# Graph network, layer 0: another order of the five units of a block, and own units cut by columns

## The chip, the cores and the metric

The kernel runs on one core of a Trainium2 chip. The metric is the device time of one execution in microseconds (us). Engines are named as in the profile: PE is TensorE's matmul (PEld its weight load), DVE is VectorE, ACT is ScalarE, POOL is GpSimd, SP is SyncE, which only issues DMAs here.

## The reference, cut to what matters

There are 50,000 nodes with 64 features and 100,000 directed edges: 25,000 drawn ones, the same reversed, and one loop for each node. The edge list is sorted by destination. Layer 0, which is all that the change touches, is

```python
h = relu(layernorm(x))
m = concat(h[src], h[dst])                       # one row for each edge, 128 wide
m = softplus(softplus(m @ W0 + b0) @ W1 + b1) @ W2 + b2
x = x + segment_sum(m, src)
```

Layer 1 takes the layer norm of the new x, sums over neighbours, and runs two small matrix products with a batch norm.

## The kernel before, in words

The program has a survey of the edges, a preparation stage (layer norm of x, written to a table in DRAM), `edges0` (layer 0), `edges1` (layer 1) and a finish. All of the change lies in `edges0`. It walks over 49 blocks of 1024 nodes (`BLOCKS`). The work of a block is five units. The two "own" units hold the loop edges of the block's nodes, 512 each. The three "far" units (0, 1, 2) hold 384 places each for the edges to other nodes.

A unit goes through this chain. Layer 1 of the network on PE (`layer1_own`, line 1017, for own units; for far ones `turn_rows`, lines 1001 and 1006, builds the input in PSUM from gathered rows, ACT's `take_in`, line 1113, copies it to SBUF, and `layer1`, line 1028, multiplies). Then softplus on ACT as an exponential (`exp`, line 1121) and a logarithm (`ln`, line 1128). Then `layer2` on PE (line 1037), exponential and logarithm again, and `layer3` on PE (line 1052 for own units, straight into the node sums in PSUM; line 1057 for far units, into a buffer). A far unit's result then goes through DVE: `add_bias` (line 867), `second` (line 878) and `third` (line 886) split it into three bf16 parts, and PE's `merge` (lines 1072 and 1075) multiplies these with one-hot matrices (`one_hot`, line 856) into the node sums. `dst_hots` (line 898) makes the one-hot matrices that `turn_rows` needs from the tile `local`.

When the last far unit of a block is merged, DVE's `add_sums` (line 921) adds the node sums to x and gives `total`. From there the layer norm of the new x runs in small steps, spread over the next two blocks: `sum_columns` (928), `mean_of_sum` (932), `centre` (936) on DVE, `square` (1142) on ACT, `variance` (942) on DVE, `log_variance` and `invert` (1146, 1152) on ACT, `normalise` (947) and `add_h1` (953) on DVE. ACT's `neighbours` (1135) copies a few columns of the node sums.

Every engine's instructions stand in an order that is written out by hand: for each of the five places of a block a list of (lag, step), where the lag says how many blocks back the step works. Engines meet by counting semaphores. On PE the order at the five places is: layer 1 of both own units, layer 2 of far 2, layer 3 of far 1, merge of far 0 (the three of the block before); layer 2 of own 0, layer 3 of far 2, merge of far 1, `turn_rows` of far 0; layer 2 of own 1, layer 1 of far 0, `turn_rows` of far 1, layer 3 of own 0, merge of far 2; layer 1 of far 1, layer 2 of far 0, `turn_rows` of far 2, layer 3 of own 1; layer 1 of far 2, layer 2 of far 1, layer 3 of far 0.

SP has one queue for the loads and stores of `edges0`. For each u it issues, in this order, `load_rows` (block u), `load_cols` (u), `load_local` (u), `store_h1` (u - 4), `store_x1` (u - 4) and `load_x` (u - 1). Each waits for its semaphore where it stands, and what is behind it waits too. `load_cols` fills the only buffer of own columns, and so waits until layer 1 of the block before has read it:

```python
wait_from(sp, pre1_done, NU * (b - 1) + UNITS.index(("own", 1)) + 1, passed_sp)
```

`store_x1` of a block sends `total` to DRAM. There are two buffers of `total`, so `add_sums` of block b waits until the store of block b - 2 has landed:

```python
dve.wait_ge(merged, GK * (b + 1))
dve.wait_ge(x_ready, b + 1)
wait_from(dve, x1_stored[q], 16 * turn)
```

Of the kernel before, what the change touches and what calls it, by code (L numbers as in the profile page):

```python
# [5 lines left out]
F32 = mybir.dt.float32  # L6
# [66 lines left out]
def gnn_program(nc, x, src, dst, w0, b0, w1, b1, w2, b2, g_w1, g_b1, g_w2, g_b2, gamma, beta, out):  # L73
    N, D = x.shape
# [35 lines left out]
    with ExitStack() as ctx:  # L110
# [61 lines left out]

        banks = [ctx.enter_context(nc.psum_tensor(f"bank{i}", [128, 512], F32)) for i in range(4)]
        node_sums = [ctx.enter_context(nc.psum_tensor(f"node_sums{i}", [128, 1024], F32)) for i in range(2)]
# [524 lines left out]

        UNITS = (("own", 0), ("own", 1), ("far", 0), ("far", 1), ("far", 2))  # L700
        NU = len(UNITS)
# [3 lines left out]
        def edges0(h0_cols):  # L705

            LAG = 2
            with ExitStack() as ph:
                def t(n, shape, k, dt=F32):
# [34 lines left out]
                     "var_done", "log_done", "rstd_done", "normed_done", "x1_ready"))  # L744
                ps_in, ps_1, ps_2, ps_raw = banks[0:4]

# [27 lines left out]
                with nc.Block("edges0") as block:  # L774
# [66 lines left out]
                    def _(dve):  # L841
# [109 lines left out]
                        def add_h1(b, q, turn):  # L951
# [3 lines left out]

                        before = [[(LAG, dst_hots(0))], [(LAG, dst_hots(1))], [(LAG, one_hot(0)), (LAG + 1, bias_x), (LAG, dst_hots(2))],
                                  [(LAG, one_hot(1)), (LAG + 1, add_sums)],
                                  [(LAG, one_hot(2)), (LAG + 1, mean_of_sum), (LAG, marks)]]
                        behind = [[(LAG + 2, variance)], [(LAG + 2, normalise)], [(LAG + 2, add_h1)],
                                  [(LAG + 1, sum_columns)], [(LAG + 1, centre), (0, indices)]]  # L960
                        stages = []
# [14 lines left out]
                    def _(pe):  # L976
                        M, T = nc.tensor.matmul, nc.tensor.transpose

                        def turn_rows(i):
                            k = UNITS[i][1]  # L980

                            def body(b, q, turn):
# [3 lines left out]
                                wait_from(pe, in_ready, GK * b + k)  # L986
                                wait_from(pe, exp1_done, NU * b + UNITS.index(("own", 1)) + 1)
                                halves = ([], [])
# [21 lines left out]

                        def layer1_own(b, q, turn):
                            wait_from(pe, exp1_done, NU * b)
                            wait_from(pe, in_ready, GK * b)
                            pe.wait_ge(cols_loaded, 16 * (b + 1))
                            for k, to in enumerate((ps_1, ps_in)):
                                half = slice(k * D, (k + 1) * D)
                                M(to[:, 0:TW], w0_own[half, :], own_cols[half, :],
                                  start=True, stop=True).then_inc(pre1_done, 1)

# [20 lines left out]
                        def layer3(i):  # L1040
                            kind, k = UNITS[i]

                            def body(b, q, turn):
                                pe.wait_ge(h2_ready, NU * b + i + 1)
                                at = slot_of(i, q)
                                if kind == "own":
                                    if k == 0:
                                        wait_from(pe, total_ready, b - 1)
                                        wait_from(pe, neighbours_ready, b - 1)
                                    for j in range(HALF):  # L1050
                                        to = sub_at(2 * j + k)
                                        last = M(node_sums[q][:, to:to + D], h2[at][:, j * P:(j + 1) * P], w2_s[:, :],
                                                 start=(k == 0 and j % (HALF // 2) == 0), stop=False, skip_group_check=True)
# [28 lines left out]
                        def order(i, unit):  # L1082
                            out = [(1, layer2(unit(1)))]
                            if i == 0:
                                out.insert(0, (0, layer1_own))
                            elif i == 2:
                                out.append((0, layer1(i)))
                            elif is_far(i):
                                out.insert(0, (0, layer1(i)))
                            if is_far(unit(-1)) and i != 1:  # L1090
                                out.append((-1, turn_rows(unit(-1))))
                            out.append((2, layer3(unit(2))))
                            if is_far(unit(3)):
                                out.append((3, merge(UNITS[unit(3)][1])))
                            if i == 1:
                                out.append((-1, turn_rows(unit(-1))))
                            return out
# [3 lines left out]
                    def _(act):  # L1101
# [14 lines left out]
                        def exp(i, psum, b_s, pre, read, to, done):  # L1116
                            def body(b, q, turn):
                                act.wait_ge(pre, NU * b + i + 1)
                                wait_from(act, read, NU * b + i - 1)
                                w, at = width(i), slot_of(i, q)  # L1120
                                A(to[at][:, 0:w], psum[:, 0:w], ACT.Exp, bias=b_s[:, :]).then_inc(done, 1)  # L1121
                            return body
# [31 lines left out]
                        def order(i, unit):  # L1154
                            p = unit(1)
                            out = [(0, exp(i, ps_in if UNITS[i] == ("own", 1) else ps_1, b0_s, pre1_done, pre2_done, h1, exp1_done)),
                                   (1, exp(p, ps_2, b1_s, pre2_done, raw_done, h2, exp2_done))]
# [12 lines left out]
                            return out  # L1170
# [1001 lines left out]
```

## Time and profile before

| what | value |
|---|---|
| three runs | 1749.52, 1752.1, 1753.69 us (median 1752.1) |
| profiled execution, its own time | 1748.86 us |
| its span, first to last instruction | 1745.8 us |
| mean granted TensorE clock over the span | 0.908 |
| busy share PE, PEld, DVE, ACT, POOL | 77%, 57%, 62%, 54%, 57% |

The table is to be read with care, as the shares are means over stages with different limits. In the profile's 40 slices, slices 7 to 24 (each 43.6 us) are `edges0`: PE stands at nine tenths there and the granted clock at full. Layer 1 comes behind it, with PE at six to seven tenths.

### The profile page before, as it was taken

How to read it: one execution, taken by the hardware profiler on the slowest of the kernel's cores; microseconds unless marked ns; L12 is line 12 of the kernel's file. 1: busy time of each engine (PE TensorE's matmuls, PEld its weight loads, DVE VectorE, ACT ScalarE, POOL GpSimd, SP SyncE). 2: the span in 40 equal slices, each digit the busy share in tenths (PEclk: the TensorE clock that was granted, in tenths of full speed). 3: DMA queues.
4: the chain of work that ended last, by engine and by line, in shares of the span. 5: the costliest groups of instructions: out<-in, count | busy, mean ns of one | idle time of the engine just before them, and what ended most of it. 6: DMA issues, size and time to landing. Idle time of an engine off the chain costs nothing. (4 is left out here: it accounts for less than half of the span.)

```text
span 1745.8 us, 38415 instructions
## 1 busy us (share of the span) xinstructions
PE 1352.4 (77%) x10949; PEld 993.5 (57%) x10949; DVE 1077.9 (62%) x3555; ACT 948.8 (54%) x2310; POOL 997.1 (57%) x1004
## 2 busy tenths in 40 slices
PE   0266659999999999999999997467667776666756
PEld 0255537777777777777777775344444444444434
DVE  8899936666666766666676666344444444444344
ACT  0499957777777777777777775012222111222245
POOL 2588845545455454545545451777777777777500
PEclk9999999999999999999999999678788788788865
DMA  1477644455554555555555553333333333333168
GB/s 38 113 169 165 155 113 124 117 146 132 132 148 121 148 121 142 136 128 143 124 147 126 137 141 80 90 68 69 75 69 69 62 74 68 69 75 68 25 197 297
DMA packets 436064, 201.68 MB, mean 116 GB/s; under 512 B 382679, under 2 KB 408804, under 8 KB 435960
## 3 DMA queue, kind: packets, MB, share of 16 engines
q1 hardware_dynamic: 341174, 141.54, 31.6%
q0 software_dynamic: 28224, 32.57, 10.1%
q10 hardware_dynamic: 66562, 26.11, 5.6%
q8 instruction: 73, 1.20, 0.3%
q14 instruction: 31, 0.25, 0.0%
HBM read 131.49 MB, written 55.79 MB: 107 GB/s over the span
## 5 line engine op out<-in xcount | busy, mean ns | idle before, releaser
L833 POOL DMA_INDIRECT fast_gathered<-h_table,fast_gather_i x441 | 420.2, 953 | 415.4 <-PE bank L1001 220.2
L1229 POOL DMA_INDIRECT fast_gathered<-h_neighbours_table,far_src x441 | 420.6, 954 | 167.9 <-issue 134.1
L1121 ACT ACTIVATE fast_h<-bank,b_s 128x384 f32<-128x384 f32 (+1 forms) x490 | 299.2, 621 | 150.5 <-PE bank L1028 113.1
L1290 PE MATMUL node_sums<-twice,fast_self_rows 128*64 128x128 f32 x784 | 126.3, 393 | 195.8 <-DMA fast_gathered<-h_neighbours_table,far_src 179.3
L1128 ACT ACTIVATE fast_h<-fast_h 128x384 f32<-128x384 f32 (+1 forms) x490 | 263.8, 558 | 0.0
L1037 PE MATMUL bank<-fast_h,w_s 128*128 128x384 f32 (+1 forms) x490 | 235.7, 563 | 28.1 <-ACT fast_h L1128 28.0
L1321 ACT ACTIVATE fast_z_in<-node_sums 128x512 f32<-128x512 f32 x49 | 29.3, 597 | 419.3 <-PE node_sums L1296 419.3
L1290 PEld LDWEIGHTS node_sums<-twice,fast_self_rows 128*64 128x64 f32 x784 | 108.3, 203 | 233.9 <-issue 209.1
L1296 PE MATMUL node_sums<-fast_hot,fast_gathered 128*64 128x256 f32 (+1 forms) x980 | 213.4, 442 | 0.0
L1275 DVE BATCH_NORM_STATS2 z_stats<-z_t (+1 forms) x48 | 33.3, 694 | 289.6 <-ACT z_t L1332 289.6
L1296 PEld LDWEIGHTS node_sums<-fast_hot,fast_gathered 128*64 128x64 f32 x980 | 140.8, 184 | 60.8 <-issue 35.9
L867 DVE TENSOR_TENSOR fast_message<-bank,b_s 128x192 f32<-128x192 f32 x147 | 52.6, 358 | 194.0 <-PE bank L1057 194.0
L1006 PE MATMUL bank<-fast_dst_hot,fast_own_rows 128*64 128x128 f32 x1568 | 161.1, 278 | 0.0
L1001 PE MATMUL bank<-ident,fast_gathered 128*64 128x128 f32 x882 | 152.5, 282 | 0.0
L1057 PEld LDWEIGHTS bank<-w_s,fast_h 128*128 128x128 f32 x882 | 121.5, 191 | 49.5 <-ACT fast_h L1128 12.1
L1240 DVE TENSOR_SCALAR fast_hot<-iota_row,from_sub 128x256 f32<-128x256 f32 (+1 forms) x441 | 127.4, 364 | 16.9 <-PE node_sums L1296 12.3
L551 POOL TENSOR_TENSOR prep_spread<-prep_tile_hot,prep_raw 128x459 f16<-128x459 f16 x49 | 94.3, 1924 | 65.4 <-DVE prep_tile_hot L572 64.1
L1006 PEld LDWEIGHTS bank<-fast_dst_hot,fast_own_rows 128*64 128x64 f32 x1568 | 125.5, 137 | 10.2 <-issue 1.5
L1037 PEld LDWEIGHTS bank<-fast_h,w_s 128*128 128x128 f32 x490 | 77.6, 190 | 83.4 <-ACT fast_h L1128 72.3
L1057 PE MATMUL bank<-w_s,fast_h 128*128 128x64 f32 x882 | 114.4, 266 | 0.5 <-ACT fast_h L1128 0.5
L898 DVE TENSOR_SCALAR fast_dst_hot<-fast_local,node_col 128x384 f32<-128x384 f32 x294 | 109.1, 412 | 7.7 <-DMA fast_local<-local_rows 7.7
L1001 PEld LDWEIGHTS bank<-ident,fast_gathered 128*64 128x64 f32 x882 | 96.9, 137 | 26.7 <-issue 26.7
(242 smaller groups left out, 2918.7 us busy)
## 6 DMA issues: line engine op xcount, KB each, us to landing
fast_local<-local_rows SPq DMA_DIRECT2D x49, 576.0 KB
h_neighbours_table<-fast_h_rows SPq DMA_DIRECT2D x49, 320.0 KB, 6.1
fast_self_rows<-h_neighbours_table SPq DMA_DIRECT2D x49, 320.0 KB, 3.1
h_table<-prep_normed ACTq DMA_DIRECT2D x49, 256.0 KB, 2.7
fast_own_rows<-h_table SPq DMA_DIRECT2D x49, 256.0 KB
fast_own_cols<-h_cols SPq DMA_DIRECT2D x49, 256.0 KB
x_plus_h<-fast_total SPq DMA_DIRECT2D x49, 256.0 KB
prep_xin<-in_x SPq DMA_DIRECT2D x48, 256.0 KB
```

The source lines that it names most:

```text
L833: pool.indirect_dma_start(gathered[slot][:, j * D:(j + 1) * D], None, h0_t, bass.IndirectOffsetOnAxis(ap=gather_i[q][:, n:n + 1], axis=0))\
L898: last = V.tensor_scalar(dst_hot[q][:, (2 * n + w) * FW:(2 * n + w + 1) * FW], local[q][:, n * FW:(n + 1) * FW], node_col[:, w:w + 1], Non ...
L1001: last = M(to, gathered[q * GK + k][:, j * D:(j + 1) * D], ident[:, :], start=True, stop=True)
L1006: last = M(to, own_rows[q][:, sub * D:(sub + 1) * D], dst_hot[q][:, at:at + P], start=(sub == lo), stop=(sub == hi - 1))
L1037: M(ps_2[:, 0:w], w1_s[:, :], h1[at][:, 0:w], start=True, stop=True).then_inc(pre2_done, 1)
L1057: last = M(ps_raw[:, j * D:(j + 1) * D], h2[at][:, j * P:(j + 1) * P], w2_s[:, :], start=True, stop=True)
L1121: A(to[at][:, 0:w], psum[:, 0:w], ACT.Exp, bias=b_s[:, :]).then_inc(done, 1)
L1128: A(to[at][:, 0:w], to[at][:, 0:w], ACT.Ln, bias=1.0).then_inc(done, 1)
L1229: pool.indirect_dma_start(gathered[q][:, c * MW:(c + 1) * MW], None, h1_t, bass.IndirectOffsetOnAxis(ap=far_src[:, tile:tile + 1], axis=0))\
L1240: last = V.tensor_scalar(hot[q % 2][:, c * HW:c * HW + (hi - lo) * P], iota_row[:, (lo - c + 1) * P:(hi - c + 1) * P], from_sub[:, bass.ds ...
L1290: nc.tensor.matmul(banks[6 + q % 2][h * D:(h + 1) * D, k * P:(k + 1) * P], self_rows[q][:, at:at + D], twice[:, :], start=(k == 0), stop=F ...
L1296: last = nc.tensor.matmul(banks[6 + q % 2][h * D:(h + 1) * D, (a - h * HALF) * P:(z - h * HALF) * P], gathered[q][:, c * MW:c * MW + D], h ...
```

## The change: what it does

The five units of a block now go own 0, far 0, own 1, far 1, far 2. An own unit no longer takes all 512 columns of one partition half of the block's columns. It takes half of the columns (256) of both partition halves, so each own unit is two matmuls of 256 columns that write into two PSUM banks, and its exponential reads both banks in one instruction. The far units' layer 1 and the rows that `turn_rows` builds use the same two banks in turn. The PE, ACT and DVE orders are rewritten for the new sequence. `load_cols`, its wait and the order of SP's queue are untouched; the place of own 1 in `UNITS`, from which the wait's number comes, changes from 1 to 2.

On PE the five places now read: layer 1 of own 0, layer 2 of far 2, layer 3 of far 1 (both of the block before), `turn_rows` of far 0; layer 2 of own 0, layer 1 of far 0, layer 3 of far 2, merge of far 1 (both of the block before); layer 1 of own 1, layer 2 of far 0, layer 3 of own 0, merge of far 2 (of the block before), `turn_rows` of far 1; layer 2 of own 1, layer 1 of far 1, `turn_rows` of far 2, layer 3 of far 0; layer 1 of far 2, layer 2 of far 1, layer 3 of own 1, merge of far 0.

```diff
-        UNITS = (("own", 0), ("own", 1), ("far", 0), ("far", 1), ("far", 2))
+        UNITS = (("own", 0), ("far", 0), ("own", 1), ("far", 1), ("far", 2))
...
-                ps_in, ps_1, ps_2, ps_raw = banks[0:4]
+                ps_1, ps_in, ps_2, ps_raw = banks[0:4]
+                ps_own = bank_pairs[0][:, :].rearrange("p (a w) -> p a w", a=2)[:, :, 0:TW // 2]
...
-                        before = [[(LAG, dst_hots(0))], [(LAG, dst_hots(1))], [(LAG, one_hot(0)), (LAG + 1, bias_x), (LAG, dst_hots(2))],
-                                  [(LAG, one_hot(1)), (LAG + 1, add_sums)],
-                                  [(LAG, one_hot(2)), (LAG + 1, mean_of_sum), (LAG, marks)]]
-                        behind = [[(LAG + 2, variance)], [(LAG + 2, normalise)], [(LAG + 2, add_h1)],
-                                  [(LAG + 1, sum_columns)], [(LAG + 1, centre), (0, indices)]]
+                        before = [[(LAG, dst_hots(1))], [(LAG, dst_hots(2)), (LAG + 1, bias_x)],
+                                  [(LAG, one_hot(0)), (LAG, marks)], [(LAG, one_hot(1)), (LAG + 1, add_sums)],
+                                  [(LAG - 1, dst_hots(0)), (LAG, one_hot(2)), (LAG + 1, mean_of_sum)]]
+                        behind = [[], [(LAG + 2, variance)], [(LAG + 2, normalise)],
+                                  [(LAG + 2, add_h1), (LAG + 1, sum_columns)], [(LAG + 1, centre), (0, indices)]]
...
-                                wait_from(pe, exp1_done, NU * b + UNITS.index(("own", 1)) + 1)
+                                if not is_far(i - 1):
+                                    pe.wait_ge(exp1_done, NU * b + i)
...
-                            for k, to in enumerate((ps_1, ps_in)):
-                                half = slice(k * D, (k + 1) * D)
-                                M(to[:, 0:TW], w0_own[half, :], own_cols[half, :],
-                                  start=True, stop=True).then_inc(pre1_done, 1)
...
+                                for h in range(2):
+                                    last = M(ps_own[:, h, :], w0_own[h * D:(h + 1) * D, :],
+                                             own_cols[h * D:(h + 1) * D, k * TW // 2:(k + 1) * TW // 2],
+                                             start=True, stop=True)
+                                last.then_inc(pre1_done, 1)
...
-                            if i == 0:
-                                out.insert(0, (0, layer1_own))
-                            elif i == 2:
-                                out.append((0, layer1(i)))
-                            elif is_far(i):
-                                out.insert(0, (0, layer1(i)))
-                            if is_far(unit(-1)) and i != 1:
+                            out.insert(0 if i in (0, 2, 4) else 1, (0, layer1(i) if is_far(i) else layer1_own(i)))
+                            if i == 3:
                                 out.append((-1, turn_rows(unit(-1))))
                             out.append((2, layer3(unit(2))))
                             if is_far(unit(3)):
                                 out.append((3, merge(UNITS[unit(3)][1])))
-                            if i == 1:
+                            if i in (0, 2):
                                 out.append((-1, turn_rows(unit(-1))))
...
-                            if i == 0:
-                                out.append((NU * 2, square))
+                            if i == 1:
+                                out.append((NU * 2 + 1, square))
                             out.append((0, ln(i, exp1_done, h1, h1_ready)))
                             if is_far(unit(-1)):
                                 out.append((-1, take_in(unit(-1))))
                             out.append((1, ln(p, exp2_done, h2, h2_ready)))
-                            if i == 0:
-                                out.append((NU * 2, log_variance))
                             if i == 1:
-                                out.insert(2, (NU * 2 + 1, invert))
+                                out.append((NU * 2 + 1, log_variance))
+                            if i == 2:
+                                out.insert(2, (NU * 2 + 2, invert))
```

## Rows read from the trace of the kernel before

**Rows 1.** Busy time by stretch: stretch, length, PE, PEld, DVE, ACT, POOL, granted clock, DMA share, GB/s.

```profile
240.00:250.00 10.00, 2.94 (x5) 1.01 (x6) 0.44 (x3) 3.18 (x4) 5.79 (x6) 1.00 0.68 175
...
500.00:600.00 100.00, 96.65 (x941) 74.15 (x940) 67.40 (x203) 76.18 (x166) 50.14 (x54) 1.00 0.54 136
...
1090.00:1100.00 10.00, 0.00 (x0) 0.00 (x0) 6.86 (x36) 0.42 (x1) 6.12 (x7) 0.50 0.72 179
```

**Rows 2.** PE in order of time, one block: start, length, operation, idle before and releaser.

```profile
505.07 0.32 PE L1006 MATMUL bank<-fast_dst_hot,fast_own_rows 128*64 128x128 f32 x1
...
506.09 1.13 PE L1037 MATMUL bank<-fast_h,w_s 128*128 128x512 f32 x2
507.05 0.59 PE L1028 MATMUL bank<-fast_in_t,w_s 128*128 128x256 f32 x2
...
507.80 0.32 PE L1006 MATMUL bank<-fast_dst_hot,fast_own_rows 128*64 128x128 f32 x1
...
516.00 1.13 PE L1017 MATMUL bank<-fast_own_cols,w_own 64*128 64x512 f32 x4
517.05 0.91 PE L1037 MATMUL bank<-fast_h,w_s 128*128 128x384 f32 x2
517.80 0.78 PE L1057 MATMUL bank<-w_s,fast_h 128*128 128x64 f32 x6
518.47 0.21 PE L1072 MATMUL node_sums<-fast_message,fast_hot 128*128 128x80 bf16 x1
...
519.75 1.13 PE L1037 MATMUL bank<-fast_h,w_s 128*128 128x512 f32 x2 [0.60 <-ACT fast_h L1128]
520.72 0.78 PE L1057 MATMUL bank<-w_s,fast_h 128*128 128x64 f32 x6
521.33 0.20 PE L1072 MATMUL node_sums<-fast_message,fast_hot 128*128 128x80 bf16 x1
...
522.03 0.32 PE L1006 MATMUL bank<-fast_dst_hot,fast_own_rows 128*64 128x128 f32 x1
```

**Rows 3.** Waits of SP's queue from 400 to 700 us: total, times, longest.

```profile
SPq L60 <- PE bank L1017: 56.9, 17, 3.4
```

**Rows 4.** SP's DMA issues in order of time: start, length of the issue, line, transfer.

```profile
517.36 0.51 SPq L784 DMA_DIRECT2D fast_own_cols<-h_cols  x1
...
519.56 0.39 SPq L812 DMA_DIRECT2D x_plus_h<-fast_total  x1
```

**Rows 5.** Line 807, the store of h1, 400 to 1000 us.

```profile
DMA to landing us min/median/max: 4.8/6.2/6.9
```

**Rows 6.** Waits of DVE in layer 0: total, times, longest.

```profile
DVE fast_total L921 <- DMA x_plus_h<-fast_total: 3.5, 2, 1.8
```

**Rows 7.** DVE in order of time: start, length, operation, idle before and releaser.

```profile
502.85 0.40 DVE L878 TENSOR_TENSOR fast_rest<-fast_message 128x240 f32<-128x240 f32 x1
503.17 0.74 DVE L898 TENSOR_SCALAR fast_dst_hot<-fast_local,node_col 128x384 f32<-128x384 f32 x2
503.82 0.35 DVE L886 TENSOR_TENSOR fast_low<-fast_rest 128x192 bf16<-128x192 f32 x1
...
507.84 0.68 DVE L953 TENSOR_TENSOR fast_total<-fast_total,fast_h_rows 128x512 f32<-128x512 f32 x1
...
510.69 0.69 DVE L921 TENSOR_TENSOR fast_total<-node_sums,fast_x_rows 128x512 f32<-128x512 f32 x1 [1.58 <-PE node_sums L1075]
511.42 0.69 DVE L928 TENSOR_REDUCE fast_mean<-fast_total 128x8 f32<-128x512 f32 x1
...
516.11 0.36 DVE L867 TENSOR_TENSOR fast_message<-bank,b_s 128x192 f32<-128x192 f32 x1 [3.16 <-PE bank L1057]
```

**Rows 8.** ACT in order of time: start, length, operation, idle before and releaser.

```profile
507.91 1.16 ACT L1121 ACTIVATE fast_h<-bank,b_s 128x384 f32<-128x384 f32 x2 [0.69 <-PE bank L1028]
508.95 0.52 ACT L1128 ACTIVATE fast_h<-fast_h 128x384 f32<-128x384 f32 x1
509.37 0.49 ACT L1113 ACTIVATE fast_in_t<-bank 128x384 f32<-128x384 f32 x1
...
518.56 0.62 ACT L1142 ACTIVATE fast_squared<-fast_centred 128x512 f32<-128x512 f32 x1
```

More of the change, by code:

```diff
@@ L171, in gnn_program @@
         dst_mark = sb("dst_mark", [128, TILES_ALL])
-        banks = [ctx.enter_context(nc.psum_tensor(f"bank{i}", [128, 512], F32)) for i in range(4)]
+        bank_pairs = [ctx.enter_context(nc.psum_tensor(f"bank_pair{i}", [128, 1024], F32)) for i in range(2)]
+        banks = [bank_pairs[i // 2][:, i % 2 * 512:(i % 2 + 1) * 512] for i in range(4)]
         node_sums = [ctx.enter_context(nc.psum_tensor(f"node_sums{i}", [128, 1024], F32)) for i in range(2)]
@@ L1009, in turn_rows, with layer1_own, body @@
                             return body
[L1011 to L1014, printed above, removed]
-                            for k, to in enumerate((ps_1, ps_in)):
-                                half = slice(k * D, (k + 1) * D)
-                                M(to[:, 0:TW], w0_own[half, :], own_cols[half, :],
-                                  start=True, stop=True).then_inc(pre1_done, 1)
+                        def layer1_own(i):
+                            k = UNITS[i][1]
+                            def body(b, q, turn):
+                                wait_from(pe, exp1_done, NU * b + i)
+                                wait_from(pe, in_ready, GK * b + k)
+                                pe.wait_ge(cols_loaded, 16 * (b + 1))
+                                for h in range(2):
[3 more added lines that the diff above has]
+                                last.then_inc(pre1_done, 1)
+                            return body
                         def layer1(i):
@@ L1050, in body @@
                                     for j in range(HALF):
-                                        to = sub_at(2 * j + k)
+                                        to = sub_at(k * HALF + j % (HALF // 2) * 2 + j // (HALF // 2))
                                         last = M(node_sums[q][:, to:to + D], h2[at][:, j * P:(j + 1) * P], w2_s[:, :],
-                                                 start=(k == 0 and j % (HALF // 2) == 0), stop=False, skip_group_check=True)
+                                                 start=(j == 0), stop=False, skip_group_check=True)
                                 else:
@@ L1120, in body @@
                                 w, at = width(i), slot_of(i, q)
-                                A(to[at][:, 0:w], psum[:, 0:w], ACT.Exp, bias=b_s[:, :]).then_inc(done, 1)
+                                if psum is ps_own:
+                                    A(to[at][:, 0:w].rearrange("p (h w) -> p h w", h=2), psum, ACT.Exp, bias=b_s[:, :])\
+                                        .then_inc(done, 1)
+                                else:
+                                    A(to[at][:, 0:w], psum[:, 0:w], ACT.Exp, bias=b_s[:, :]).then_inc(done, 1)
                             return body
@@ L1155, in order @@
                             p = unit(1)
-                            out = [(0, exp(i, ps_in if UNITS[i] == ("own", 1) else ps_1, b0_s, pre1_done, pre2_done, h1, exp1_done)),
+                            out = [(0, exp(i, ps_1 if is_far(i) else ps_own, b0_s, pre1_done, pre2_done, h1, exp1_done)),
                                    (1, exp(p, ps_2, b1_s, pre2_done, raw_done, h2, exp2_done))]
-                            if i == 0:
-                                out.append((NU * 2, square))
+                            if i == 1:
+                                out.append((NU * 2 + 1, square))
                             out.append((0, ln(i, exp1_done, h1, h1_ready)))
```

## The prediction

> **What bounds the kernel now.** I read the stretches first. In the middle of layer 0 PE is busy 96.65 of 100 us at full granted clock, with ACT at 76 and DVE at 67 [rows 1]. So PE sets the pace there, and the reader should ask what PE is still waiting for. PE's order of time answers that. One block takes 522.03 - 505.07 = 16.96 us, and in it stands one idle of 0.60 us, before layer 2 of own 0, released by ACT's logarithm [rows 2]. The rest is work: 16.36 us. Without that wait, and with everything else unchanged, layer 0 could give back at most about 0.6 us a block, 28 us in all. This is the most that a new order can win.
>
> Then I read what does not appear as a loss: SP's queue. SP stands still until PE's own layer 1 (line 1017) lets `load_cols` go, 57 us in 17 blocks [rows 3]. Only behind it are `load_local`, both stores and `load_x` issued. The x1 store leaves 519.56 - 517.36 = 2.20 us after the load of own columns [rows 4]. The reader should see that this release stands at the start of PE's block before, and that `add_sums`, which needs the x1 store landed, stands at 510.69, that is 510.69 + 16.96 = 527.65 one block on [rows 2, 7]. The store has until 10.3 us after the columns' issue. It already fails to meet that twice: two of `add_sums`' waits end with the store [rows 6].
>
> **The change part by part.** *The own units' layer 1.* Before, four matmuls of 512 columns take 517.05 - 516.00 = 1.05 us for both units [rows 2]. After, each unit has four of half the width. Layer 1 of far 0 is cut in 256 and 128 columns, and its 507.80 - 507.05 = 0.75 us equals the 517.80 - 517.05 = 0.75 us of an uncut 384 [rows 2]. So cutting costs nothing there, and I take 0.52 for each unit. The bounds are 0.52 and 1.05 (no saving from half the width); less is excluded, as the columns stay the same in number. One exponential over two banks is not in the trace; I take it like one of 512. ACT waits for others where it matters below, so nothing hangs on it.
>
> *The wait that goes.* Layer 2 of own 0 came after three steps of PE while ACT did an exponential of far 2, the square and the logarithm. After, `turn_rows` of far 0 (506.09 - 505.07 = 1.02 us) stands in between and the square has moved. So the 0.60 us go.
>
> *The waits that come on PE.* Two are late next. From the start of layer 1 of far 0 to ACT's first exponential are 507.91 - 507.05 = 0.86 us, then the pair of 384 and 512 columns takes 508.95 - 507.91 = 1.04 [rows 2, 8]. After, the square comes next (0.62, of which some 0.08 overlaps what follows), then the logarithm (0.52): layer 2 of far 0 can start at 0.86 + 1.04 + 0.54 + 0.52 = 2.96. PE's work in between is 0.75 + layer 3 of far 2 (521.33 - 520.72 = 0.61) + merge of far 1 (522.03 - 521.33 = 0.70) + 0.52 = 2.58. That is a wait of 0.38. At far 1 the same pair, the logarithm's 0.42 up to `take_in` (509.37 - 508.95) and `take_in`'s 0.49 make 2.81 before layer 1 of far 2, against 0.75 + 1.02 + 0.67 (layer 3, 518.47 - 517.80) = 2.44 of PE: 0.37 [rows 2, 8]. By PE and ACT alone a block is 16.36 + 0.75 = 17.1 us.
>
> *The wait that comes on DVE, and decides.* `load_cols` waits for own 1, and own 1 now stands in the third place of PE's block. So the whole burst of SP starts later: `load_local`, `store_h1`, `store_x1` and `load_x` are queued behind it. `add_sums` keeps its fourth place. PE's merge of far 2 stands right behind own 1, so `add_sums` would be ready within about 4 us of it; the x1 store, for which it must wait, needs far more. I follow the loop from the start of own 1:
>
> - to the issue of the columns' load: before 517.36 - 516.00 = 1.36 with 512 columns [rows 2, 4], now 0.53 less: 0.83
> - to the issue of the x1 store: 2.20 [rows 4]
> - to its landing. The page has no landing for this store. The h1 store, issued just before it in the same burst, takes 6.2 in the median, 4.8 to 6.9 [rows 5]. From above, 10.3 - 2.20 = 8.1, as `add_sums` waits for it only twice [rows 6]. I take 6.2, the nearest row, and keep 4.8 and 8.1.
> - DVE up to `third` of far 0, which is queued behind: `add_sums` 0.69, `add_bias` of far 0 0.36, `add_h1` 0.68, `sum_columns` 0.69, `second` 0.40, `dst_hots` of the next block 0.74, `third` 0.35, in sum 3.91; each begins some 0.08 before the listed end of the one before (502.85 + 0.40 - 503.17), six times: 3.43 [rows 7]
> - PE's merge of far 0, which needs `third`. The 18 matmuls of far 1's merge take 0.70; this one has 15: 0.58
> - PE from there to the next own 1: 0.52 (own 0) + 0.75 (layer 2) + 0.67 (layer 3) + 1.02 (`turn_rows`) + 0.96 (layer 2 of 512, 507.05 - 506.09) + 0.75 (layer 1) + 0.61 + 0.70 = 5.98 [rows 2]
>
> Sum: 0.83 + 2.20 + 6.2 + 3.43 + 0.58 + 5.98 = 19.22 us a block. PE reaches this merge 17.1 - 5.98 - 0.58 = 10.5 us after own 1 and finds `third` at 12.66, so it idles 2.1 us and both waits of the part above vanish in that. The new block is 2.26 us longer. It holds for 47 blocks, as the first two have no earlier store: 106 us. The profiled execution of 1748.9 us (span 1745.8) becomes 1855; the median of the runs is 3.2 above it, so I forecast 1858.
>
> *The rest.* `take_in`, `neighbours` and the small norm steps move, and each has room once PE idles. `neighbours` now waits behind `add_sums`, some 10 us after own 1, and the last logarithms of ACT still end before PE's next own 0. `load_local` has 9 us before `dst_hots`. The gathers are paced by PE as before.
>
> The Trainium skill ("DMA: Bandwidth & Descriptors", section "Two DMAs through the same engine are not ordered") says that nothing orders transfers across the 16 DMA engines. By that the x1 store need not land right after the h1 store; with the 8.1 as its landing the block would be 21.1 us and the time 1948. The two waits that the store already ended bear this out as an occasional case only.
>
> **Rivals.** *The store lands in time* (0.08). If it lands 4 us after its issue or sooner, DVE is done before PE comes, and PE and ACT alone set 17.1 us: +0.15 x 48 = 7 us, 1759. For it: own 1 no longer shares its first 4 us with the gathers of the far rows. Against it: the fastest landing of a like store is 4.8 [rows 5].
>
> *Faster* (0.06). As before, but ACT also runs ahead at both places, because the logarithm of far 0 is ready before PE asks. PE then has only its 16.36 us: -0.60 x 48 = -29 us, 1723. It decides where the store lands by about 3.3 us after its issue and both 0.38 us are overestimated. For it: the removed wait is real [rows 2]. Against it: both need to be wrong at once.
>
> *The clock falls as well* (0.04). PE's idle of 2 us each block could lower the granted clock. With no matmul for 10 us it stood at 0.50 (1.2 GHz), but with PE busy 2.94 of 10 us it stayed at 1.00 (2.4 GHz) [rows 1], so I give it little. PE's 6.56 us in the loop would double at most; in a quarter of the blocks that is another 77 us, 1935. The Trainium skill ("TensorE: Matmul & The Clock Gate", section "Why this matters for your kernels") asks for no idle gaps between bursts of matmuls, as the clock is halved behind them; that is this rival.
>
> *Nothing changes* (0.02): the gain and the new waits cancel, at 1752.
>
> **How the numbers follow.** The late store has 0.80. Its own range comes from the landing: 4.8 gives 17.82, +0.86 x 47 = 40 and 1792; 6.9 gives 19.92, 139 and 1891; 8.1 gives 1948; a half own unit at 1.05 would add 0.53 x 47 = 25. I take 1785 to 1925, which leaves out little of it and half of the clock's case. About 0.2 is left out: the store in time, the faster case and the late tail. Slower by over 0.2% (3.5 us, about what a measurement of this kernel can tell from no change) are the late store, the store in time and the clock: 0.91 after a little for a 1759 that turns out smaller. Same: 0.03. Faster: 0.06.
>
> **What would show it.** In the changed kernel's waits `add_sums` (line 921 before) should be released by the DMA of the x1 store, some 5 us in nearly every block. PE should idle about 2 us a block before the merge of far 0, released by DVE's `third`; the 0.60 before own 0's layer 2 should be gone; a block should take about 19.2 us; the x1 store's issue should follow own 1 by 3 us; PE's busy share in layer 0 should fall to some 85%, the granted clock staying at 1.00. The forecast is wrong if `add_sums` is still released by PE's merge, or if a block comes out under 17.5 us.

## The result, and the profile after

The changed kernel takes 1863.4 us in the median of four runs (1859.8 to 1867.8), the kernel before 1751.6. The ratio is 1.064, with an interval of 1.0618 to 1.0663. The forecast was 1858. The sum came out, but not each of its terms did: misses of opposite signs offset each other.

Line numbers after are a few higher: `add_sums` is line 923, `third` 888, the merges 1080 and 1083, the own units' layer 1 1022, `layer1` of far units 1036, `layer2` 1045, `layer3` 1060 (own) and 1065 (far). The page of the profile first: shares of the span by engine and 40 slices.

```profile
PE 1401.0 (75%) x11145; PEld 1034.8 (56%) x11145; DVE 1092.0 (59%) x3555; ACT 936.1 (50%) x2310; POOL 1007.5 (54%) x1004
...
PE   0366669989989898998988988657666667676666
...
L923 DVE TENSOR_TENSOR fast_total<-node_sums,fast_x_rows 128x512 f32<-128x512 f32 x49 | 33.9, 691 | 200.4 <-DMA x_plus_h<-fast_total 199.0
```

PE no longer stands at nine tenths through layer 0. The last row is the first to look at: `add_sums` is idle for 200 us in all, and 199 of them end with the landing of the x1 store. Before, two waits of 3.5 us in all did [rows 6]. The list of waits on DVE from 400 to 1100 us (total, times, longest) says the same by block, 4.4 us each:

```profile
DVE fast_total L923 <- DMA x_plus_h<-fast_total: 158.8, 36, 5.7
```

and PE's list for the same stretch shows who pays:

```profile
PE node_sums L1080 <- DVE fast_low L888: 54.2, 37, 2.7
PE bank_pair L1045 <- ACT fast_h L1135: 11.5, 36, 0.3
PE bank_pair L1036 <- ACT fast_in_t L1116: 7.4, 36, 0.2
```

The 0.60 us before own 0's layer 2 [rows 2] is gone, as forecast. PE now waits 1.5 us a block for `third` before the merge of far 0, 0.32 before layer 2 of far 0 and 0.20 before layer 1 of far 2. One turn of the loop can be read across three engines. SP's issues in order of time (start, length of the issue, line, transfer):

```profile
502.40 0.51 SPq L786 DMA_DIRECT2D fast_own_cols<-h_cols  x1
...
504.77 0.38 SPq L814 DMA_DIRECT2D x_plus_h<-fast_total  x1
...
520.84 0.51 SPq L786 DMA_DIRECT2D fast_own_cols<-h_cols  x1
...
523.04 0.39 SPq L814 DMA_DIRECT2D x_plus_h<-fast_total  x1
...
545.99 0.38 SPq L814 DMA_DIRECT2D x_plus_h<-fast_total  x1
```

DVE in order of time, with the idle before and what ended it:

```profile
509.81 0.69 DVE L923 TENSOR_TENSOR fast_total<-node_sums,fast_x_rows 128x512 f32<-128x512 f32 x1 [4.19 <-DMA x_plus_h<-fast_total]
...
512.87 0.34 DVE L888 TENSOR_TENSOR fast_low<-fast_rest 128x192 bf16<-128x192 f32 x1
...
529.77 0.69 DVE L923 TENSOR_TENSOR fast_total<-node_sums,fast_x_rows 128x512 f32<-128x512 f32 x1 [5.50 <-DMA x_plus_h<-fast_total]
```

and PE in order of time:

```profile
501.50 0.70 PE L1022 MATMUL bank_pair<-fast_own_cols,w_own 64*128 64x256 f32 x4
...
503.26 1.00 PE L1060 MATMUL node_sums<-w_s,fast_h 128*128 128x64 f32 x8
504.10 0.20 PE L1080 MATMUL node_sums<-fast_message,fast_hot 128*128 128x80 bf16 x1
...
513.26 0.21 PE L1080 MATMUL node_sums<-fast_message,fast_hot 128*128 128x80 bf16 x1 [1.10 <-DVE fast_low L888]
...
513.88 0.70 PE L1022 MATMUL bank_pair<-fast_own_cols,w_own 64*128 64x256 f32 x4
514.52 0.91 PE L1045 MATMUL bank_pair<-fast_h,w_s 128*128 128x384 f32 x2
...
519.93 0.70 PE L1022 MATMUL bank_pair<-fast_own_cols,w_own 64*128 64x256 f32 x4
...
533.29 0.25 PE L1080 MATMUL node_sums<-fast_message,fast_hot 128*128 128x80 bf16 x1 [2.68 <-DVE fast_low L888]
```

From own 1 at 501.50 to the columns' issue 0.90, to the x1 issue 2.37, to `add_sums` 5.04, to the end of `third` 3.40, to the merge 0.05, to the next own 0 0.62, to the next own 1 6.05: 18.43 us. In the next turn the store needs 529.77 - 523.04 = 6.73, and PE idles 2.68 us instead of 1.10. Behind that idle comes something to which the forecast gave a chance of 0.04. Busy time by stretch (length, engines, granted clock, DMA share, GB/s), first from one `add_sums` to the next, then in 2 us steps through the idle of 2.68, which ends at 533.29, and behind it:

```profile
529.77:550.86 21.09, 18.01 (x157) 13.78 (x155) 11.57 (x35) 12.04 (x28) 7.20 (x9) 0.84 0.42 104
509.81:529.77 19.96, 18.34 (x170) 14.22 (x171) 11.70 (x34) 13.08 (x29) 9.89 (x11) 1.00 0.48 118
550.86:569.05 18.19, 16.82 (x162) 13.02 (x162) 11.54 (x34) 12.72 (x29) 9.09 (x10) 1.00 0.49 124
```

```profile
530.00:532.00 2.00, 0.61 (x6) 0.47 (x5) 2.00 (x5) 1.42 (x5) 1.42 (x2) 1.00 0.62 133
532.00:534.00 2.00, 0.71 (x12) 0.71 (x13) 1.97 (x9) 0.68 (x2) 0.47 (x1) 0.63 0.14 28
534.00:536.00 2.00, 2.00 (x12) 1.24 (x10) 1.33 (x4) 0.31 (x1) 0.00 (x0) 0.50 0.00 0
536.00:538.00 2.00, 2.00 (x8) 1.41 (x6) 0.00 (x0) 1.20 (x3) 0.82 (x1) 0.50 0.00 0
538.00:540.00 2.00, 2.00 (x19) 1.71 (x19) 1.62 (x5) 0.38 (x2) 1.39 (x3) 0.67 0.08 16
```

The granted clock falls to 0.50 (1.2 GHz) while PE waits and stays there until about 539 us, and the block that follows takes 21.09 us though its own store needed only 550.86 - 545.99 = 4.87. From one `add_sums` to the next, 44 blocks between 316 and 1168 us take 19.37 us in the mean, where the same blocks took 16.92 before: 34 at full clock with 18.90, and 10 at 0.84 to 0.92 with 20.95.

### The profile page after: what moved, and what is told of

It is laid out like the page before. It is cut to its first block and busy times, and to the rows that moved or that the text cites. A ratio compares the mean times of both kernels' runs of the same rounds, so it can differ in the third digit from the quotient of the medians.

```text
span 1861.4 us, 38877 instructions
## 1 busy us (share of the span) xinstructions
PE 1401.0 (75%) x11145; PEld 1034.8 (56%) x11145; DVE 1092.0 (59%) x3555; ACT 936.1 (50%) x2310; POOL 1007.5 (54%) x1004
## 5 line engine op out<-in xcount | busy, mean ns | idle before, releaser
L1128 ACT ACTIVATE fast_h<-bank_pair,b_s 128x384 f32<-128x384 f32 (+1 forms) x392 | 224.5, 607 | 95.1 <-PE bank_pair L1036 80.9
L1045 PE MATMUL bank_pair<-fast_h,w_s 128*128 128x384 f32 (+1 forms) x490 | 249.9, 593 | 15.3 <-ACT fast_h L1135 15.3
L1009 PE MATMUL bank_pair<-fast_dst_hot,fast_own_rows 128*64 128x128 f32 x1568 | 165.7, 283 | 3.3 <-DMA fast_gathered<-h_table,fast_gather_i 3.3
L1004 PE MATMUL bank_pair<-ident,fast_gathered 128*64 128x128 f32 x882 | 156.2, 287 | 0.0
L1080 PE MATMUL node_sums<-fast_message,fast_hot 128*128 128x80 bf16 x784 | 96.5, 201 | 68.1 <-DVE fast_low L888 68.1
L1009 PEld LDWEIGHTS bank_pair<-fast_dst_hot,fast_own_rows 128*64 128x64 f32 x1568 | 129.5, 140 | 10.4 <-issue 4.0
L1065 PEld LDWEIGHTS bank_pair<-w_s,fast_h 128*128 128x128 f32 x882 | 119.4, 199 | 25.5 <-issue 14.4
L869 DVE TENSOR_TENSOR fast_message<-bank_pair,b_s 128x192 f32<-128x192 f32 x147 | 52.1, 354 | 126.1 <-PE bank_pair L1065 126.1
L1065 PE MATMUL bank_pair<-w_s,fast_h 128*128 128x64 f32 x882 | 124.1, 279 | 0.6 <-ACT fast_h L1135 0.6
L1080 PEld LDWEIGHTS node_sums<-fast_message,fast_hot 128*128 128x128 bf16 x784 | 82.0, 105 | 74.4 <-DVE fast_low L888 74.4
```

The lines of the kernel that those rows point to most:

```text
L1004: last = M(to, gathered[q * GK + k][:, j * D:(j + 1) * D], ident[:, :], start=True, stop=True)
L1009: last = M(to, own_rows[q][:, sub * D:(sub + 1) * D], dst_hot[q][:, at:at + P], start=(sub == lo), stop=(sub == hi - 1))
L1045: M(ps_2[:, 0:w], w1_s[:, :], h1[at][:, 0:w], start=True, stop=True).then_inc(pre2_done, 1)
L1080: M(node_sums[q][:, to:to + MW], hot[q * GK + k][:, at:at + P], upper_halves(part[q][:, c * MW:(c + 1) * MW]), start=False, stop=False, sk ...
```

## The experiments

Theory: the x1 store, issued behind `load_cols`, sets the block through `add_sums`, `third` and the merge of far 0. Rival 1: the new order and the cut own units cost the time themselves. Rival 2: the later burst of transfers as a whole does. Each group was timed beside the kernel before on the same chip.

**The store's wait taken away in two ways.** In the first, the new x goes into another tile, so that `total` is free for `add_sums`. SP and PE keep their order; `centre`, which writes that tile, now waits for the store:

```diff
-                                         groups(total[q][:, :], D)).then_inc(x1_stored[q], 16)
+                                         groups(centred[q][:, :], D)).then_inc(x1_stored[q], 16)
...
                             dve.wait_ge(x_ready, b + 1)
-                            wait_from(dve, x1_stored[q], 16 * turn)
...
                             dve.wait_ge(mean_done, b + 1)
+                            wait_from(dve, x1_stored[q], 16 * turn)
...
-                            V.tensor_tensor(groups(total[q][:, :], D), groups(total[q][:, :], D),
+                            V.tensor_tensor(groups(centred[q][:, :], D), groups(total[q][:, :], D),
```

> The changed kernel, but add_h1 writes the new x into the tile centred (free by then) and store_x1 reads it from there. So add_sums no longer waits for the store; centre waits in its place, some 3 us later in the order. SP's queue and every PE and ACT instruction stay as in the changed kernel. Theory (the late x1 store sets the block): add_sums is released by PE's merge, PE's idle before the merge of far 0 goes, a block falls from 18.9 us to about 17.2 (PE's work of the changed kernel with its two short waits for ACT), granted clock back at 1.00 in layer 0; time 1764, between 1752 and 1778. Rival 1 (the cut own units and the new order cost the time themselves): the time stays above 1840. Rival 2 (the later burst of transfers as a whole, local and columns included): another transfer takes the place of the store as releaser, time 1800 to 1860.

In the second, only SP's order changes:

```diff
-rounds(sp, [(0, load_rows), (0, load_cols), (0, load_local), (LAG + 2, store_h1), (LAG + 2, store_x1), (1, load_x)], BLOCKS, 2)
+rounds(sp, [(0, load_rows), (LAG + 2, store_h1), (LAG + 2, store_x1), (1, load_x), (0, load_local), (0, load_cols)], BLOCKS, 2)
```

> The changed kernel, with SP's queue reordered only: load_rows, store_h1, store_x1, load_x, load_local, and load_cols last, so that no store stands behind the wait for own 1. Theory (late x1 store): the store leaves right after add_h1 and has landed long before add_sums; as with the new x in centred, 1764, between 1752 and 1778, block about 17.2 us. Rival 1 (units and order cost the time): above 1840. Rival 2 (the whole burst): also about 1764, so this run does not tell it from the theory.

Measured: 1788.2 (ratio to before 1.0209, 1.0192 to 1.0226) and 1788.3 (1.0217, 1.0200 to 1.0234). Two edits that share nothing but the store's wait give the same 75 us back. In the first, the burst still starts at own 1, so rival 2 falls. The granted clock is 1.00 again from 400 to 1000 us, and a block takes 17.61 us in the mean of both. But both stay 24 us above the 1764 expected and 37 above before, so something of rival 1 is true. PE's waits in the first of them, from 400 to 1000 us:

```profile
PE bank_pair L1045 <- ACT fast_h L1135: 10.8, 34, 0.3
PE node_sums L1080 <- DVE fast_low L888: 9.6, 34, 0.3
PE bank_pair L1036 <- ACT fast_in_t L1116: 6.9, 34, 0.2
```

These are 0.32, 0.28 and 0.20 us a block; a wait for `third` is still there. In PE's order of time each costs more than it shows, as the start-to-start times tell:

```profile
501.65 0.70 PE L1022 MATMUL bank_pair<-fast_own_cols,w_own 64*128 64x256 f32 x4
502.67 0.91 PE L1045 MATMUL bank_pair<-fast_h,w_s 128*128 128x384 f32 x2 [0.32 <-ACT fast_h L1135]
...
508.83 0.88 PE L1065 MATMUL bank_pair<-w_s,fast_h 128*128 128x64 f32 x6
509.92 0.49 PE L1036 MATMUL bank_pair<-fast_in_t,w_swapped 128*128 128x128 f32 x2 [0.20 <-ACT fast_in_t L1116]
...
511.32 1.00 PE L1060 MATMUL node_sums<-w_s,fast_h 128*128 128x64 f32 x8
513.22 0.70 PE L1022 MATMUL bank_pair<-fast_own_cols,w_own 64*128 64x256 f32 x4
```

**The stores ahead, and two swaps on ACT.**

```diff
-                            if i == 1:
-                                out.append((NU * 2 + 1, square))
+                            if is_far(unit(-1)) and i == 3:
+                                out.append((-1, take_in(unit(-1))))
                             out.append((0, ln(i, exp1_done, h1, h1_ready)))
-                            if is_far(unit(-1)):
+                            if i == 1:
+                                out.append((NU * 2 + 1, square))
+                            if is_far(unit(-1)) and i != 3:
                                 out.append((-1, take_in(unit(-1))))
```

> The changed kernel with SP's queue reordered (stores ahead of load_cols), and two swaps on ACT: the square behind the logarithm of far 0, and take_in of far 2 ahead of the logarithm of far 1. Theory (two short waits of PE for ACT are left, 0.32 and 0.20 us in the changed kernel's trace): both go, a block falls by about 0.5 us to 16.7, time 1740, between 1732 and 1752, below the kernel before. Rival (the waits move to the next step, as ACT's chain is only reordered): 1760 to 1770, as with the reordered queue alone.

Measured: 1801.4 (1.0286, 1.0269 to 1.0304), 13 us worse than the stores ahead alone, where 24 us better than those was expected (1740 against 1764); the rival's 1760 to 1770 was missed too. Both waits for ACT went, and DVE took their place. PE's only listed wait from 400 to 1000 us:

```profile
PE node_sums L1080 <- DVE fast_low L888: 30.8, 67, 0.7
```

It now comes 67 times in some 34 blocks, so before two merges instead of one. The square behind the logarithm makes DVE's `variance` later (its wait grows from 0.69 to 1.1 us), and `second` and `third` of far 2 stand behind `variance`.

**Each short wait with its own remedy.** On top of the stores ahead, the square goes to place 0, where ACT waits for PE anyway:

```diff
-                            if i == 1:
-                                out.append((NU * 2 + 1, square))
                             out.append((0, ln(i, exp1_done, h1, h1_ready)))
+                            if i == 0:
+                                out.append((NU * 2, square))
```

> The changed kernel with SP's stores ahead of load_cols (1788 measured, block 17.62 us against 16.95 before), and ACT's square moved from between the two exponentials and the logarithm of far 0 to place 0, behind the logarithm of own 0, where ACT waits for PE anyway. Theory (what is left of the loss is short waits of PE, each with its own cause: 0.32 us before layer 2 of far 0 behind the square, 0.20 with slower layer 3 at take_in of far 2, 0.28 before the merge of far 0, and 0.23 from the own units' matmuls): the first wait goes, block 17.25, time 1770, between 1764 and 1778. Rival (ACT's chain is the bound there as a whole, the wait moves to the next step): 1785 to 1791.

Or, instead, DVE's norm steps and the next `dst_hots` go behind `third` of far 0:

```diff
-                            stages += before[i][:1]
+                            if i != 4:
+                                stages += before[i][:1]
                             if is_far(late):
                                 stages.append((LAG - (i - 3) // NU, third(UNITS[late][1])))
+                            if i == 4:
+                                stages += behind[3] + before[i][:1]
...
-                            stages += behind[i]
+                            if i != 3:
+                                stages += behind[i]
```

> The changed kernel with SP's stores ahead of load_cols, and DVE's add_h1, sum_columns and dst_hots of the next block moved behind second and third of far 0, so that PE's merge of far 0 has its operand about 1.9 us earlier. Theory (short waits, each with its own cause): PE's 0.28 before the merge of far 0 goes, block 17.34, time 1775, between 1769 and 1781. Rival (PE is released by the steps before it and would only wait later): 1785 to 1791.

Or both, with `take_in` of far 2 ahead of the logarithm of far 1:

```diff
+                            if i == 3:
+                                out.append((-1, take_in(unit(-1))))
                             out.append((0, ln(i, exp1_done, h1, h1_ready)))
+                            if i == 0:
+                                out.append((NU * 2, square))
-                            if is_far(unit(-1)):
+                            if is_far(unit(-1)) and i != 3:
                                 out.append((-1, take_in(unit(-1))))
```

> The changed kernel with SP's stores ahead of load_cols, the square at place 0, take_in of far 2 ahead of the logarithm of far 1, and third of far 0 ahead of add_h1 and sum_columns. Theory (short waits, each with its own cause): all three waits go, what is left of the loss is 0.23 us of own matmuls, and before's 0.60 is won; block 16.6, time 1738, between 1730 and 1748, under the kernel before. Rival (as one wait goes the next takes its place): 1755 to 1790.

Measured: 1770.2 (1.0105, 1.0088 to 1.0122), 1764.3 (1.0075, 1.0058 to 1.0092) and 1727.4 (0.9862, 0.9846 to 0.9879). The square was worth 18 us as expected. `third` was worth 24 instead of 13. The three together gave 61, which leaves 19 for `take_in`, by difference only. All three are 24 us below the kernel before and below the expected 1730 to 1748; this is the fastest version of the study, with 16.36 us a block. PE waits for nothing any more, as the stretch from 500 to 600 us and the order of time of that kernel say:

```profile
500.00:600.00 100.00, 100.00 (x1001) 79.22 (x999) 71.00 (x208) 76.80 (x170) 54.44 (x56) 1.00 0.55 141
```

```profile
501.90 0.70 PE L1026 MATMUL bank_pair<-fast_own_cols,w_own 64*128 64x256 f32 x4
502.53 0.91 PE L1049 MATMUL bank_pair<-fast_h,w_s 128*128 128x384 f32 x2
...
508.70 0.88 PE L1069 MATMUL bank_pair<-w_s,fast_h 128*128 128x64 f32 x6
509.41 0.45 PE L1040 MATMUL bank_pair<-fast_in_t,w_swapped 128*128 128x128 f32 x2
...
510.78 1.00 PE L1064 MATMUL node_sums<-w_s,fast_h 128*128 128x64 f32 x8
512.22 0.70 PE L1026 MATMUL bank_pair<-fast_own_cols,w_own 64*128 64x256 f32 x4
```

Beside the rows of the kernel with the new x in `centred` the true prices can be read: own 1 to layer 2 is 0.63 instead of 1.02 (0.39 for a shown 0.32), layer 3 of far 0 to layer 1 of far 2 is 0.71 instead of 1.09 (0.38 for a shown 0.20), layer 3 of own 1 to the next own 0 is 1.44 instead of 1.90 (0.46 for a shown 0.28). Together 1.23 us, times 48 blocks 59 us, against 61 measured. The Trainium skill ("Perfetto Trace Analysis", section "Tensor Engine Instruction (MATMUL, LD_WEIGHTS)") says that a matmul's end in the trace is an estimate and not an observation; these rows are in line with it, as an idle counted from that end was 0.07 to 0.18 us too short.

One price stands on the other side. Layer 3 of an own unit takes 504.10 - 503.26 = 0.84 us in the changed kernel and 0.83 to 0.84 in the fastest, up to the next step; in the kernel before it is 509.98 - 509.04 = 0.94:

```profile
509.04 1.10 PE L1052 MATMUL node_sums<-w_s,fast_h 128*128 128x64 f32 x8
509.98 0.20 PE L1072 MATMUL node_sums<-fast_message,fast_hot 128*128 128x80 bf16 x1
```

With two own units this gives 0.20 us a block back. The change also has these matmuls go through the node sums in another order; whether that is the reason was not tried.

**The clock.** Two matmuls whose result nobody reads are put where PE idles in the changed kernel:

```diff
+                                if k == 0:
+                                    for _ in range(2):
+                                        M(ps_in[:, 0:256], w1_s[:, :], iota_row[:, 0:256], start=True, stop=True)
                                 pe.wait_ge(third_ready, GK * b + k + 1)
```

> The changed kernel as it is (late x1 store included), with two matmuls of 256 columns more ahead of each merge of far 0, whose result nobody reads: about 1.0 us of PE work where PE idles 1.5 us in the mean. Theory (the clock): in the changed kernel 8 of 47 blocks run at a granted clock of 0.84 and 4 at about 0.92, and take up to 3 us more, each behind a long idle of PE; with the idle filled in part, the clock stays at 1.00 in more of them, and the time falls to 1835 to 1855 though PE has more to do. Rival (the long blocks are long by the store's landing alone and the clock only follows): 1863 or more, blocks of 21 to 22 us remain.

Measured: 1846.8 (1.0544, 1.0517 to 1.0571), 17 us less with more work. Of the same 44 blocks, three and not ten run below full clock (the expectation's eight at 0.84 are six, with four at about 0.92). The store's long landings are still there. From one `add_sums` to the next, a block whose store took 7.10 us and the one behind it:

```profile
541.34:561.67 20.33, 19.69 (x178) 15.25 (x178) 11.54 (x35) 13.33 (x30) 10.72 (x11) 1.00 0.50 118
561.67:581.64 19.97, 17.38 (x158) 13.04 (x157) 11.43 (x35) 12.28 (x28) 7.41 (x8) 0.91 0.46 111
```

So the fallen clock is a cost of its own and not only a sign of a late store. The filler held it only in part.

**The late burst alone, in the kernel before.** One number of the kernel before is changed, so that the columns' load waits for a later step of PE:

```diff
-wait_from(sp, pre1_done, NU * (b - 1) + UNITS.index(("own", 1)) + 1, passed_sp)
+wait_from(sp, pre1_done, NU * (b - 1) + UNITS.index(("far", 1)) + 1, passed_sp)
```

> The kernel before with one number changed: load_cols waits for layer 1 of far 1 (fourth place of PE's block) and not for own 1 (first place). Unit order, own units and norm steps stay as before. Theory (a burst of SP that starts late makes add_sums wait for the x1 store, and DVE's third, PE's merge of far 0 and the block follow): the x1 store is issued about 3.2 us after that layer 1 and lands 5 to 6 us later, some 8 us after add_sums' place; merge of far 0 comes 4 to 5 us late, a block takes 21.0 to 22.2 us at full clock, and time is 1945 to 2000, more where PE's longer idle lowers the clock. Rival (unit order and cut cost the time, not the burst): 1752, unchanged.

and the same with `("far", 0)`, 3.4 us earlier:

> The kernel before with one number changed: load_cols waits for layer 1 of far 0 (third place of PE's block), 3.4 us earlier than in the run that waited for far 1 and lost 357 us. Theory (the loop through SP's burst, the store's landing and what stands behind add_sums; in that run ACT's neighbours stood behind it and held the exponentials of far 2 back): add_sums waits for the store by about 5 us in each block, and the loss falls steeply with the 3.4 us, by some 3.4 us a block at full clock and more where the clock comes back; time 1770 to 1900. Rival (any delay of the burst past own 1 costs the same): about 2100.

Measured: 2107.2 (1.2029, 1.2009 to 1.2049) and 1843.0 (1.0536, 1.0509 to 1.0562). No unit moved, and the loss is there: a late burst needs no new order and no cut to cost as much. As the whole burst is late here, this does not tell the store from the rest; the new x in another tile did. The first is 107 us above the range that was expected, and the way it goes is not the one I expected. PE's list from 400 to 1100 us of the kernel that waits for far 1:

```profile
PE bank L1017 <- ACT fast_h L1121: 168.1, 28, 6.7
```

and ACT's order of time there:

```profile
507.76 0.52 ACT L1128 ACTIVATE fast_h<-fast_h 128x384 f32<-128x384 f32 x1
515.42 0.34 ACT L1135 ACTIVATE fast_h_rows<-node_sums 128x64 f32<-128x64 f32 x2 [7.14 <-DVE fast_total L921]
515.65 1.06 ACT L1121 ACTIVATE fast_h<-bank,b_s 128x384 f32<-128x384 f32 x2
```

`neighbours` waits for `add_sums` on ACT, and far 2's exponential, which PE's next own units need, is queued behind it. The late store has a second way to PE, and here it is the longer one. It is so with far 0 as well, from 400 to 1000 us, beside 6.0 us for `third`:

```profile
PE bank L1017 <- ACT fast_h L1121: 46.0, 32, 2.8
```

The granted clock stood at 0.83 to 0.86 in nearly every block with far 1, so the 2107 contain both.

**A control, and the three remedies with the late store.** The kernel before with SP's new order alone:

> Control: the kernel before, with SP's stores and load_x ahead of load_local and load_cols, and nothing else. Theory: before, the x1 store lands in time in all but two blocks, so the queue's order is worth nothing there; 1750 to 1753, no change. Rival (the queue's order is a gain of its own, which the changed kernel with reordered stores also had): under 1740.

1752.4, a ratio of 1.0008 (0.9998 to 1.0017): no change. The fastest version with SP's old order:

> The kernel with the square at place 0, take_in of far 2 early and third of far 0 ahead of add_h1, sum_columns and dst_hots, but with SP's queue as in the changed kernel, so that the x1 store still leaves behind load_cols. Theory (the loop from own 1 through the store's landing to the merge of far 0): add_sums still waits 4 to 5 us for the store, but what stands between it and the merge is shorter by the 1.9 us of the three steps moved, so a block with the usual landing of 5.0 to 5.4 us is bound by PE at 16.6 and one with 6.3 to 6.9 takes about 18; time 1735 to 1785. Rival (the waits of PE for ACT were the main loss, the store a small one): 1727 to 1735, as with the stores ahead.

1798.5 (1.0264, 1.0245 to 1.0283), 13 us above the expected end. At full clock, blocks whose store landed in 4.7 to 5.2 us do take 16.7 to 17.8 us, and those with more than 6 take 17.9 to 19.1. But 10 of 44 blocks are below full clock, as many as in the changed kernel, and take 19.86 in the mean against 17.54 for the others. The expectation had left the clock out.

## Why the prediction came out, point by point

- *PE sets the pace, and a new order can win at most about 28 us.* Right: the fastest version, with PE busy all the time, wins 24 (16.36 for 16.92 us a block).
- *The own units' layer 1 at 0.52 each.* Mis-sized: 513.88 to the next layer 2 at 514.52 is 0.64 after, and 0.63 in the fastest version. The sum of both is 0.23 us a block more than the 1.05 before, 11 us in all. The row chosen, a product cut in 256 and 128 columns [rows 2], did not carry over. What the sum had no term for is the 0.20 that the own units' layer 3 gives back.
- *The 0.60 us go; two waits for ACT of 0.38 and 0.37 come.* Right in place: they show as 0.32 and 0.20 and cost 0.39 and 0.38.
- *By PE and ACT alone a block is 17.1 us.* Wrong: 17.62 with the store's wait removed, and 1788 for the rival "the store lands in time", not 1759. This step missed the 0.23 and the 0.20 above and a third wait of 0.46, for `third` of far 0, behind `add_bias`, `add_h1`, `sum_columns`, `second` and `dst_hots`: 17.11 + 0.23 - 0.20 + 0.46 = 17.60. The prediction listed exactly these steps, but only as a part of the late store's loop. Its forecast stood, as in that loop PE's own waits are covered.
- *The loop through the store.* Shown: both edits that free `add_sums` of the store give 75 us of the 112 back, the clock's share among them, and delaying the burst alone in the kernel before makes a loss of its own. The remaining 37 are the three short waits (59) and the own units' layer 1 (11), less their layer 3 (10) and the 0.60 won (29), and some 6 that are not told apart; three remedies turned these into a gain.
- *The store lands 6.2 us after its issue.* Mis-sized: 5.3 in the median and 5.5 in the mean of 45 blocks (4.7 to 6.9) from its issue to the start of `add_sums`. The h1 store [rows 5] was a neighbour, not a twin: by the page of the profile it moves 320 KB, this one 256. Nor is the time a constant of the store: in the kernel before with its columns' load late it was 6.5 in the median behind far 1 and 5.2 behind far 0. In 47 blocks the 6.2 is, by the mean, some 34 us too much.
- *The rest of the loop, 13.02 us.* 13.39 in the turn shown above: 0.9 for 0.83, 2.37 for 2.20, 3.40 for 3.43, 0.62 for 0.58, 6.05 for 5.98, and 0.05 between `third` and the merge. This is 17 us too little.
- *The granted clock stays at 1.00.* Wrong: 10 of 44 blocks ran below it, 20.95 against 18.90 us, some 20 us in all. I had given it 0.04, as the clock had stayed at full through a stretch with PE busy 2.94 of 10 us [rows 1]. The rule of the Trainium skill named there ("TensorE: Matmul & The Clock Gate", section "Why this matters for your kernels") agrees with the rows above in this: the clock was halved behind an idle between bursts. The gap of 2.68 us that did it is shorter than those against which the rule warns. By weight it should have been a part of the likeliest case.

So the forecast's 106 us were met by 112, because 34 too much on the landing stood against 17 on the loop, some 20 on the clock, and some 5 on the first blocks, one of which took 22.43 us. The loop that it named was the mechanism; the fallen clock was missing from it, and the closeness of the number was in part luck.

## What to carry to other kernels

When a unit moves, look up every semaphore wait whose number comes from its place, and then what is queued behind each of those waits: here a load issued at 502.40, whose columns PE next reads at 513.88, held back a store for which DVE stood waiting, though neither line was edited. Write the loop down with all its engines, the queue's issues included. A step that stands between an operand and its consumer on an in-order engine (norm steps ahead of `third`, `square` ahead of a logarithm, `neighbours` ahead of an exponential) is free only until something upstream of it is late; move it to where its engine waits anyway.

## What the runs showed of the hardware

PE's idle of 2.68 us was followed by a granted clock of 0.50 for some 6 us, and one of 1.10 us was not. But an idle of 2.73 us at 1076 us left it at 1.00 (below it the stretch from one `add_sums` to the next), so the same wait is cheap or dear from block to block:

```profile
1076.40 0.21 PE L1080 MATMUL node_sums<-fast_message,fast_hot 128*128 128x80 bf16 x1 [2.73 <-DVE fast_low L888]
```

```profile
1072.95:1091.40 18.45, 15.20 (x156) 11.71 (x155) 11.53 (x34) 12.24 (x28) 7.28 (x9) 1.00 0.50 121
```

A store of 256 KB that is queued behind three transfers landed in 4.7 to 6.9 us in the changed kernel, with no order in the blocks that I could see; why it varies was not tried. Two fp32 matmuls of 512 columns on 64 rows each took 1.05 us as a pair, and of 256 columns 0.64: half of the columns cost more than half of the time.
